# One product for two heads' values, SP issuing half of the reciprocals' spread, and group openers behind a step's other products

**Trace summary.** How to read it: one execution, slowest core, us unless ns; L and a number is a source line. 1 busy time by engine, 2 the same in 40 slices (tenths; PEclk the granted TensorE clock), 3 DMA queues, 4 the chain that set the end, 5 groups by cost and what they waited for, 6 DMA issues and landing times. The chain is left out here.

```text
span 2293.3 us, 48656 instructions
## 1 busy us (share of the span) xinstructions
PE 2099.6 (92%) x14580; PEld 2021.3 (88%) x14580; DVE 1596.9 (70%) x4319; ACT 1082.8 (47%) x2850; POOL 1591.3 (69%) x2317
## 2 busy tenths in 40 slices
PE   5999999999999999999999299999999999999980
PEld 4899999999999999999988299999999999999980
DVE  5578877777778777878787356665666666666657
ACT  2454444444444444444444145454544545454545
POOL 3466767676767676767666667777777777777766
PEclk8999999999999999999999599999999999999995
DMA  7656565656565656565643243201010101001338
GB/s 200 151 132 150 133 148 132 148 131 147 132 146 132 146 133 145 132 146 132 146 105 85 56 93 49 41 5 29 3 31 5 31 5 29 4 4 23 56 45 340
DMA packets 235842, 223.52 MB, mean 97 GB/s; under 512 B 90648, under 2 KB 216067, under 8 KB 234689
## 3 DMA queue, kind: packets, MB, share of 16 engines
q1 hardware_dynamic: 135872, 147.40, 25.5%
q10 hardware_dynamic: 45568, 59.31, 11.2%
q0 software_dynamic: 54272, 15.20, 5.4%
HBM read 154.56 MB, written 98.38 MB: 110 GB/s over the span
## 5 line engine op out<-in xcount | busy, mean ns | idle before, releaser
L1175 POOL DMA_INDIRECT x_tokens<-yout,e_entry x240 | 383.6, 1598 | 180.0 <-DVE yout L1356 133.7
L678 PE MATMUL Y<-p,vp 128*102 128x198 f32 x1536 | 360.0, 344 | 21.8 <-ACT ysb L491 19.3
L447 POOL DMA_INDIRECT expert_lists<-entry,slot x256 | 300.2, 1173 | 54.2 <-issue 54.2
L1371 DVE TENSOR_TENSOR a<-UP,gate 128x384 f32<-128x384 f32 x320 | 178.4, 558 | 218.2 <-ACT gate L1311 212.7
L1160 POOL DMA_INDIRECT rows<-x_wide,e_entry x240 | 249.5, 1039 | 79.1 <-issue 72.0
L1311 ACT ACTIVATE gate<-GT 128x384 f32<-128x384 f32 x320 | 157.4, 492 | 297.2 <-PE UP L1253 297.1
L496 ACT ACTIVATE p<-ST 128x396 f32<-128x396 f32 x384 | 190.7, 497 | 223.4 <-PE ST L650 218.7
L141 POOL TENSOR_TENSOR word_p<-word_p 1x1 f32<-1x1 f32 x416 | 93.2, 224 | 256.9 <-ACT p L498 244.3
L413 POOL TENSOR_TENSOR x_lo<-x,x_hi 128x396 fp32r<-128x396 f32 x192 | 205.6, 1073 | 76.8 <-ACT x_hi L467 72.9
L678 PEld LDWEIGHTS Y<-p,vp 128*102 128x102 f32 x1536 | 221.3, 170 | 36.5 <-POOL p L435 19.0
L854 DVE TENSOR_REDUCE rm<-S 128x2 f32<-128x256 f32 x384 | 161.7, 421 | 85.9 <-PE S L669 80.2
(11 more groups left out here) (220 smaller groups left out, 6540.8 us busy)
## 6 DMA issues: line engine op xcount, KB each, us to landing
x<-in_xt ACTq DMA_DIRECT2D x180, 198.0 KB
q<-qk_features SPq DMA_DIRECT2D x384, 74.2 KB
k<-qk_features SPq DMA_DIRECT2D x192, 148.5 KB
qk_features<-qk_hi SPq DMA_DIRECT2D x96, 198.0 KB, 2.9
qk_features<-qk_lo SPq DMA_DIRECT2D x96, 198.0 KB, 3.8
rb<-rd ACTq DMA_DIRECT2D x128, 74.2 KB
t_x<-x_tokens SPq DMA_DIRECT2D x15, 576.0 KB, 7.5
out<-t_o ACTq DMA_DIRECT2D x15, 576.0 KB, 7.3
```

The lines of the kernel that those rows point to most:

```text
L447: pool.indirect_dma_start(d["lists"][:, :], bass.IndirectOffsetOnAxis(ap=slot[o][0:REAL[t], t, c:c + 1], axis=0), entry[o][0:REAL[t], t, c ...
L678: return pe.matmul(Y[0:VW1, 0:TI], v0, p32[b][:, hh, 0:TI], start=start, stop=stop)
L1175: pool.indirect_dma_start(d["x1"][:, :], row_of(cc, t), yout[q][:], None, bounds_check=N - 1, oob_is_err=False, compute_op=ALU.add)\
L1371: dve.tensor_tensor(a32[m % 2][:], UP[m % 2][:, 0:TILE3], gate[m % 2][:], ALU.mult)\
```

**Starting point.**

- median of 3 runs: 2298.15 us (2297.8 to 2298.42)
- profiled execution, its own time: 2295.04 us
- its span in the profile: 2293.3 us
- TensorE (PE) busy: 2099.6 us, 92%
- VectorE (DVE) busy: 1596.9 us, 70%
- GpSimd (POOL) busy: 1591.3 us, 69%
- ScalarE (ACT) busy: 1082.8 us, 47%
- reciprocal rd<-ysb, 6x198: 128 of 1.386 us
- copy ysb<-Y, 102x198: 0.33 us each
- maxima rm<-S, two instructions a step: 0.42 and 0.56 us

**Reference program.**

```python
emb = concat([cls, (x / 255) patches @ W + b]) + pos_emb         # 64 x 197 x 192
q, k, v = split(emb @ w_attn + b_attn)                           # 12 heads of 16
att = softmax(causal(q @ k.T / sqrt(16)))
y = (att @ v) @ w_proj + b_proj
h = layernorm(emb + y)
out = zeros
for kth in range(2):                                             # top 2 of 8 experts
    xg = tokens of each expert, up to the capacity
    hid = xg @ W1; ye = (hid[:512] * silu(hid[512:])) @ W2
    out[tokens] += weight * ye
return layernorm(h + out)
```

**Change tried.**

- Value products: the value blocks of the two heads of a step become one block of VM = 116 columns (head 0 at columns 0 to 51, head 1 at 64 to 115), so that one product takes both heads' p as 396 moving columns, and a second one both heads' last keys as 140. The tile Y has 396 columns in place of 198; half of what it holds belongs to no output.
- ScalarE copies the two useful blocks of Y in two instructions (rows 0 to 51 of the first 198 columns, rows 64 to 115 of the others).
- The reciprocals are taken over 68 rows, of which 6 are used. Their spread is two DMAs of 48 rows: SP issues the second block's in steps 0, 3 and 6, ScalarE the first block's, and both in step 9.
- The projection's products contract over 116 rows in place of 97 and 96.
- In the steps that open a group (2, 5, 8, 11) the value products come after the step's other products. Embedding piece (0, 2) moves from step 4 to step 5.

```diff
-VW1 = CH + NH // 2
-KV = 2 * NH * VW1
+OB, GH = 64, NH // 4
+V0 = 1 + GH
+VM = OB + V0 + GH * HD
+VSTEP = VM + HD
...
-EMBED = {3: (0, 0), 4: (0, 2), 7: (0, 4), 9: (1, 0), 10: (1, 2), 11: (1, 4)}
+EMBED = {3: (0, 0), 5: (0, 2), 7: (0, 4), 9: (1, 0), 10: (1, 2), 11: (1, 4)}
...
+        HALF = 2 * GH * VSTEP
+
+        def value_columns(im, hf, j):
+
+            at = hf * HALF + j // GH * (GH * VSTEP) + j % GH * VM
+            return vp[im][0:T1 if hf else P, at:at + VM]
...
+                    if s in (0, 3, 6) and is_step((i - 1) * STEPS + (s - 2) - LAG_PV):
+
+                        im, j, back = value_step(s - 2)
+                        grp = j // 3
+                        sp.wait_ge(s_rd, (i - back) * 4 + (im * 2 + grp) + 1)
+                        src = rd[OB + 1:OB + V0, grp, :].unsqueeze(1).broadcast_to([GH, HD, TI])
+                        sp.dma_start(rb[OB + V0:VM, grp, :], src).then_inc(s_rb[grp], 16)
...
-                        act.activation(ysb[0:VW1, grp, :], Y[0:VW1, 0:TI], ACT.Copy).then_inc(s_yc, 1)
+                        act.activation(ysb[0:V0 + GH * HD, grp, :], Y[0:V0 + GH * HD, 0:TI], ACT.Identity,
+                                       bias=ident[0:V0 + GH * HD, 0:1])
+                        act.activation(ysb[OB:VM, grp, :], Y[OB:VM, TI:TP], ACT.Identity,
+                                       bias=ident[OB:VM, OB:OB + 1]).then_inc(s_yc, 1)
...
-                        src = rd[CH:VW1, grp, :].unsqueeze(1).broadcast_to([NH // 2, HD, TI])
-                        act.dma_start(rb[:, grp, :], src).then_inc(s_rb[grp], 16)
+                        for at in (0, OB) if s == 9 else (0,):
+                            src = rd[at + 1:at + V0, grp, :].unsqueeze(1).broadcast_to([GH, HD, TI])
+                            act.dma_start(rb[at + V0:at + V0 + GH * HD, grp, :], src).then_inc(s_rb[grp], 16)
...
-                            dst = bass.AP(vp[im], hf * NH * VW1,
-                                          [[KV, rows], [6 * VW1, 2], [VW1 + HD, 6], [1, HD]])
-                            act.activation(dst, src[0:rows, 0:C].rearrange("p (g h e) -> p g h e", g=2, h=6),
+                                act.wait_ge(s_vset, 6)
+                            dst = bass.AP(vp[im], hf * HALF + V0, [[KV, rows], [VSTEP, 6], [OB, 2], [1, HD]])
...
-                heads = [(hh, 2 * j + hh) for hh in range(2)]
-                opens = j % 3 == 0
-
-                def first_keys(hh, h, start, stop):
-                    v0 = vp[im][:, h * VW1:(h + 1) * VW1]
-                    return pe.matmul(Y[0:VW1, 0:TI], v0, p32[b][:, hh, 0:TI], start=start, stop=stop)
-
-                def last_keys(hh, h):
-                    v1 = vp[im][0:T1, (NH + h) * VW1:(NH + h + 1) * VW1]
-                    pe.matmul(Y[0:VW1, P:TI], v1, p32[b][0:T1, hh, TI:TI + T1], start=False, stop=False)
-
-                if opens:
-                    first_keys(*heads[0], True, False)
-                for hh, h in heads:
-                    last_keys(hh, h)
-                if not opens:
-                    first_keys(*heads[0], False, False)
-                first_keys(*heads[1], False, j % 3 == 2).then_inc(s_pv, 1)
+                both = Y[0:VM, 0:TP].rearrange("p (h c) -> p h c", h=2)
+                pe.matmul(both, value_columns(im, 0, j), p32[b][:, :, 0:TI], start=(j % GH == 0), stop=False)
+                pe.matmul(both[:, :, P:TI], value_columns(im, 1, j), p32[b][0:T1, :, TI:TI + T1],
+                          start=False, stop=(j % GH == GH - 1)).then_inc(s_pv, 1)
...
+                    def value_part():
+                        if is_step(n - LAG_PV):
+                            im, j, back = value_step(s)
+                            m = n - LAG_PV
+                            if j % 3 == 0:
+                                wait(pe, s_yc, (i - back) * 4 + (im * 2 + j // 3))
+                            if j == 0:
+                                pe.wait_ge(s_vset, 6)
+                                pe.wait_ge(s_vc, (i - back) * 4 + (2 * im + 2))
+                            pe.wait_ge(s_mask, m * 2 + 2)
+                            values(im, j, (s + 1) % 3)
+
+                    def other_products():
+                        for name in g.pieces(s):
+                            b = g.bank[name]
...
+                                    for f in range(2):
+                                        mm = pe.matmul(G[b][0:rows, hf * CX:(hf + 1) * CX],
+                                                       y[im][:, f, col:col + rows], wp[:, f, :],
+                                                       start=(f == 0), stop=(f == 1))
...
+                    if s % 3 == 2:
+                        other_products()
+                        value_part()
+                    else:
+                        value_part()
+                        other_products()
...
-                        dve.wait_ge(s_rb[grp], ((i - back) * 2 + (im + 1)) * 16)
-                        dve.tensor_tensor(y[im][0:CH, grp, :], ysb[0:CH, grp, :], rb[:, grp, :],
+                        dve.wait_ge(s_rb[grp], ((i - back) * 2 + (im + 1)) * 32)
+                        dve.tensor_tensor(y[im][:, grp, :], ysb[0:VM, grp, :], rb[:, grp, :],
...
-                        dve.reciprocal(rd[CH:VW1, grp, :], ysb[CH:VW1, grp, :])\
+                        dve.reciprocal(rd[0:OB + V0, grp, :], ysb[0:OB + V0, grp, :])\
```

More of the change, by code:

```diff
@@ L69 @@
 REAL = [T - P if hf else P for _, hf, _, _ in TILES]
-VW1 = CH + NH // 2
-KV = 2 * NH * VW1
+OB, GH = 64, NH // 4
+V0 = 1 + GH
+VM = OB + V0 + GH * HD
+VSTEP = VM + HD
+KV = 2 * WA
 ROWS_QK = 3 * 2 * HD
@@ L211, in attention_block @@
         wa_hi, wa_lo = sb("wa_hi", [P, 2, WA], F32R), sb("wa_lo", [P, 2, WA], F32R)
-        wp, wpt = sb("wp", [CH + 1, 2, CX], F32), sb("wp_turned", [CH, 2, C], F32)
+        wp, wpt = sb("wp", [VM, 2, CX], F32), sb("wp_turned", [CH, 2, 2 * VM], F32)
         wg, wgc = sb("wg", [CH, 2, E], F32), sb("wg_centred", [CH, 2, E], F32)
@@ L215, in attention_block @@
         bps = sb("bp_wide", [CH, 2, P], F32)
-        bqk, bv = sb("bqk", [P, 3], F32), sb("bv", [CH, 2], F32)
-        bvs = sb("bv_columns", [CH, 2, P], F32)
+        bqk, bv = sb("bqk", [P, 3], F32), sb("bv", [VM, 2], F32)
+        bvs = sb("bv_columns", [VM, 2, P], F32)
         bp = sb("bp", [P, CX], F32)
@@ L244, in attention_block @@
         ysb = sb("ysb", [P, 2, TI], F32)
-        rd, rb = sb("rd", [P, 2, TI], F32), sb("rb", [CH, 2, TI], F32)
-        y = [sb(f"y{n}", [CH + 1, 2, TI], F32) for n in range(2)]
+        rd, rb = sb("rd", [P, 2, TI], F32), sb("rb", [VM, 2, TI], F32)
+        y = [sb(f"y{n}", [VM, 2, TI], F32) for n in range(2)]
         r = sb("r", [P, 4, CX], F32)
@@ L459, in _ @@
         def _(act):
-            act.dma_start(wp[0:CH, :, E:], d["wp"]).then_inc(s_w, 16)
+            act.dma_start(wp[:, :, E:], d["wp"]).then_inc(s_w, 16)
             for dst, name in loads:
@@ L542, in body @@
                             if isinstance(i, int) and i == 1:
-                                act.wait_ge(s_vset, 4)
-                            dst = bass.AP(vp[im], hf * NH * VW1,
-                                          [[KV, rows], [6 * VW1, 2], [VW1 + HD, 6], [1, HD]])
-                            act.activation(dst, src[0:rows, 0:C].rearrange("p (g h e) -> p g h e", g=2, h=6),
+                                act.wait_ge(s_vset, 6)
+                            dst = bass.AP(vp[im], hf * HALF + V0, [[KV, rows], [VSTEP, 6], [OB, 2], [1, HD]])
+                            act.activation(dst, src[0:rows, 0:C].rearrange("p (j b e) -> p j b e", j=6, b=2),
                                            ACT.Copy).then_inc(s_vc, 1)
@@ L627, in _ @@
                 for f in range(2):
-                    mm = pe.matmul(G[1][0:CH, h * E:(h + 1) * E], wpt[:, f, h * CH:(h + 1) * CH], wgc[:, f, :],
+                    mm = pe.matmul(G[1][0:VM, h * E:(h + 1) * E], wpt[:, f, h * VM:(h + 1) * VM], wgc[:, f, :],
                                    start=(f == 0), stop=(f == 1))
@@ L633, in _ @@
             for f in range(2):
-                pe.matmul(G[1][:, 0:CX], bvs[:, f, :], wp[0:CH, f, :], start=(f == 0), stop=False)
+                pe.matmul(G[1][:, 0:CX], bvs[:, f, :], wp[:, f, :], start=(f == 0), stop=False)
             for f in range(2):
@@ L717, in body @@
                         mask_scores()
[L718 to L782, removed]
-                            pe.matmul(G[b][:, w:w + K2 * E], onesb, acc[:, 4], start=True, stop=True)\
-                                .then_inc(full[b], 1)
@@ L785, in body @@
-                    if "E" in stages and s in EMBED:
-                        embed(i + 1, *EMBED[s])
+                    def value_part():
[9 more added lines that the diff above has]
+                            values(im, j, (s + 1) % 3)
@@ new lines, in other_products @@
+                    def other_products():
+                        for name in g.pieces(s):
+                            b = g.bank[name]
```

(82 more changed lines are left out.)

**After the run.** The kernel now needs 2.2% less time.

The kernel after takes 2245.27 us (median of 4 runs, 2242.49 to 2246.18), against 2297.98 us before in the same comparison: a ratio of 0.9776, 95% interval 0.9764 to 0.9789. It is 52.7 us faster, inside the forecast range and 4.7 us under the forecast of 2250. The profiled execution took 2242.49 us.

The account below looks back on a forecast made before the run. TensorE was taken to set the pace during the image pairs, busy 388 of 400 us. Merge (35 to 50 us) and order (12 to 19), less maxima waits (5 to 15), summed to 48 us off: 2250 us, range 2226 to 2282.

Parts of the forecast that it names:

- The 12 to 19 us: Steps 2, 5, 8, 11: other products ahead of the opening ones win back 12 to 19 of 19.3 us waited for Y's copy.
- The products' saving: Value products on TensorE: four double-width passes for eight save 0.09 to 0.13 us a step, 35 to 50 us over 384 steps.
- the longer copy: ScalarE's copy of Y becomes two instructions, 0.33 us more each time, with other products now ahead of those waiting for it.
- ScalarE was unimportant at 193 of 400 us: ScalarE gains some 42 us of copies, held unimportant because it is busy only 193 of 400 us.
- 5 to 15 us back as waits for the maxima: TensorE's shorter step meets an unchanged VectorE step, so 5 to 15 us of gain return as waits for row maxima.
- The way to the other side: Half the spread behind SP's large transfers, 0.7 us late in 128 groups: some 90 us waited, 2338 us; slower given 0.07.

**Why the prediction was right in its time and wrong in its reasons.**

**The main cause of the gain is the order of the products, not the merge.** The time, 2245.3 us, lies inside the forecast range and the direction was right. But the kernel before with the new order alone (in the steps that open a group the value products behind the others, and an embedding piece in step 5 in place of 4), value products unmerged, one copy, one spread, took 2246.2 us: all of the 52.7 us. The forecast had given 35 to 50 us to the merge and 12 to 19 to the order. That its sum came out within 5 us was luck: its largest term brought nothing on balance, and its second brought 52.

**The order was mis-sized.** The 12 to 19 us came from the 19.3 us for which the profile says that the opening value products waited for the copy of Y. Two things were missed. First, the idle time before a matmul counts from the modelled end of the one before. In step 2 of a body (12 steps, one pair of images) the product that adds the causal mask to the scores, just ahead of the opening product, started 0.84 us before it on average, where nothing waits 0.11 us, and the modelled 0.27 us of that product hid a part; in step 8 it was 0.39 us. From start to start these two gaps were 32 us over the 32 pairs. Steps 2, 8 and 11 became 1.58 us a body shorter, and 0.46 came back in steps 0, 3 and 9 behind them: 36 us net. The Trainium skill says in "Perfetto Trace Analysis", section "Tensor Engine Instruction (MATMUL, LD_WEIGHTS)", that the end of a TensorE instruction is an estimate; the rows here agree, as that mask product is shown 0.27 us long where the next one starts after 0.11. TensorE showed as busy for 388 of 400 us before and for 392 after, though a body of 38.06 us had become one of 36.30. Second, the embedding piece moved into step 5 was counted only as one more product to stand ahead. Step 5 had no other product and took 1.65 us, and VectorE, with a 1.39 us reciprocal in it, fell behind, so that step 7 waited for the row maxima. With the order alone step 7 went from 4.31 to 3.71 us, 19 us over 32 pairs. No run made one of these two moves without the other; the split is read from the steps.

**The products' saving was sized right where it acts, and the longer copy was put at nothing against it.** Ahead of a projection a step's value products went from 1.03 to 0.90 us, as forecast (0.09 to 0.13 us a step, 35 to 50 us in all). As a net gain it failed: the kernel with order and merge is 0.9 us faster than with the order alone, which is nothing. The steps that open no group gained 0.12 to 0.19 us over the order alone, but for step 1, which now waits for VectorE's split of h. Steps 2, 5 and 8, which open a group, got 0.35, 0.23 and 0.37 us longer. The forecast took the products ahead of the opening product to hide the longer copy. They don't hide all of it: in these three steps the opening product starts 0.42 to 0.53 us after the product ahead of it in place of 0.18, and its wide passes then take 0.09 us longer, some 38 us over the pairs. With each head's products apart again on the merged layout (blocks of 116 columns, two copies, two spreads) the kernel took 2294.4 us; so the layout costs 48 us over the order alone, most of it this wait, and the merge only earns them back. With only the wide products, those over the first 128 keys, apart by head it took 2246.4 us: the earning is all in the short products, those over the last keys.

**The copy was mis-sized and its role misread.** It was put at 0.33 us more. It went from 0.33 to 0.83 us, 65 us over 128 copies in place of 42, and ScalarE's busy time rose by 77 us. That ScalarE was unimportant at 193 of 400 us did not hold: what counts is what stands ahead of the copy in its program, not its share. With the merge and the old order, the copy bare before the opening product, the kernel took 2334.7 us, 37 more than before, so the order is what makes the merge bearable. Yet leaving out the second of the two copies in the kernel after, and with it the values of every second head, brought nothing, 2248.1 us: the waits for the copy went, and TensorE waited 23.1 us for the row maxima in their place. The forecast of 5 to 15 us back as waits for the maxima was wrong for the kernel after (14.6 us before, 5.3 after), but it names the bound that stands behind the copy.

**The way to the other side did not happen.** The spread behind the large transfers of SP's queue was feared late. VectorE waited for a spread four times in the whole run, 9.2 us, against twice and 4.5 us before. On the contrary, issuing both halves from ScalarE cost 27 us (2272.1 us), since each issue keeps ScalarE from its next copy for 0.75 us.

Open: the merge with a copy as short as before and less work on VectorE ahead of the maxima was not tried, so what the merge would be worth there is not shown. Nor were the wider blocks, the short passes behind the wide ones and the second spread told apart in what is left of the 48 us.

**What to carry to other kernels.**

Measure a wait on TensorE from start to start of its instructions, and compare the same step where nothing waits: idle time counted from modelled ends missed two fifths of it here (19.3 us of 32). Before shortening products, see whether the instruction that waits can stand behind others that don't; here moving lines in one engine's program brought 52 us, and rebuilding the layout of the products nothing on top. A wait that has moved behind other products is not yet gone: look at the distance to the product ahead of it there too. And when a change has several parts, run each alone on the old kernel as well as taking each out of the new one: taking the merge out of the new kernel cost 49 us, and putting it in beside the order gained none.

**What the runs showed of the hardware that had not been expected.**

- A copy from PSUM by Identity with a bias column took 412 ns at 52x198, a plain Copy 326 ns at 102x198: 86 ns more, though of fewer rows. The Trainium skill, "ScalarE: Activation LUTs", section "What ACT_TABLE_LOAD costs", says that each pointer operand adds about 93 ns to an ACTIVATE; the 86 ns here agree, if the bias column is what the copy pays for.
- The issue of a spread took 0.77 us on ScalarE for 48 rows and 0.79 us for 96: cutting this transfer in two doubled the issue time.
- The reciprocal took 1.38 us over 68 rows and 1.39 over 6.
- A short pass of 70 moving columns cost 83 ns with a block of 102 columns and 90 ns with one of 116, while passes of 198 moving columns cost the same one by one or in pairs (0.33 us for two).
- After a wait of the opening product its two wide passes took 0.75 us from start to start in place of 0.66.
